# Mixer edge sums from counts and contiguous rows instead of gathers; 4, 8 and 6 steps a round; ScalarE's context loop written out

**Profile.** One profiled execution on the slowest core, in us unless ns is written; L12 is line 12 of the kernel. 1 busy time (PEld: TensorE's weight loads), 2 busy tenths in 40 slices (PEclk: granted clock), 3 DMA queues, 4 the chain that ended last, 5 costly groups with the idle time before them and its releaser, 6 DMA issues. The chain is left out here.

```text
span 6776.5 us, 116339 instructions
## 1 busy us (share of the span) xinstructions
PE 5346.1 (79%) x22570; PEld 3967.8 (59%) x22571; DVE 3862.4 (57%) x11940; ACT 2052.8 (30%) x4816; POOL 3866.4 (57%) x3575
## 2 busy tenths in 40 slices
PE   0668988799987998799878978777777358878897
PEld 0557776677766777588756767444444123335556
DVE  3645555455554555444373434777777477777563
ACT  1434444444453444433313312222222110001221
POOL 1627776377745777277740001777777148888442
PEclk7889999899998999899989989888787579999898
DMA  9536665366644666266650012999999435552001
GB/s 179 107 74 112 115 112 96 81 112 116 115 77 97 113 116 112 60 111 108 93 154 9 0 41 92 314 312 316 314 314 312 101 99 166 167 167 78 7 0 42
DMA packets 514405, 866.27 MB, mean 128 GB/s; under 512 B 73705, under 2 KB 361344, under 8 KB 514164
## 3 DMA queue, kind: packets, MB, share of 16 engines
q0 software_dynamic: 221888, 436.97, 31.4%
q1 hardware_dynamic: 292404, 428.02, 21.0%
HBM read 579.51 MB, written 285.27 MB: 128 GB/s over the span
## 5 line engine op out<-in xcount | busy, mean ns | idle before, releaser
L2019 POOL DMA_INDIRECT scores_rows<-kv_d,scores_idx x848 | 826.1, 974 | 922.1 <-ACT scores_idx L1213 655.1
L1443 POOL DMA_INDIRECT edge_sums<-both_e_comb,both_e_sidx x600 | 955.4, 1592 | 306.0 <-issue 159.4
L2069 PE MATMUL scores_qe_ps<-Q,scores_hotT 125*128 x1696 | 716.5, 513 | 274.1 <-DVE scores_prod L2082 244.8
L1429 POOL DMA_INDIRECT both_e_rows<-xn_d,both_e_didx x600 | 606.6, 1011 | 523.2 <-DVE both_e_didx L1392 288.3
L1255 POOL TENSOR_TENSOR sum_wr<-sum_rows,MK_SC 128x264 f32<-128x264 f32 x848 | 601.7, 721 | 286.1 <-DMA sum_rows<-v_steps_d 199.7
L1268 PE MATMUL sum_sums_ps<-sum_wr,sum_hot 128*125 128x264 f32 x1696 | 550.9, 423 | 152.8 <-POOL sum_wr L1255 130.7
L2069 PEld LDWEIGHTS scores_qe_ps<-Q,scores_hotT 125*128 125x128 f32 x1696 | 319.8, 235 | 487.5 <-issue 471.6
L756 PE MATMUL both_hid_ps<-both_hbT,m_W 128*128 128x250 f32 x2400 | 571.3, 381 | 6.7 <-ACT both_hbT L664 6.6
L778 PE MATMUL both_ff_ps<-m_W,both_gelu 128*125 128x256 f32 x2400 | 567.4, 379 | 0.4
L1475 PE MATMUL both_e_bank_ps<-both_e_rows,both_e_same 128*128 128x257 f32 x1200 | 383.5, 401 | 172.8 <-ACT both_e_comb L1486 170.6
L1268 PEld LDWEIGHTS sum_sums_ps<-sum_wr,sum_hot 128*125 128x125 f32 x1696 | 252.0, 187 | 451.7 <-POOL sum_wr L1255 357.5
(11 more groups left out here) (619 smaller groups left out, 10632.1 us busy)
## 6 DMA issues: line engine op xcount, KB each, us to landing
v_steps_d<-scores_rows SPq DMA_DIRECT2D x212, 528.0 KB
sum_rows<-v_steps_d SPq DMA_DIRECT2D x212, 528.0 KB, 3.5
both_e_srow<-src_tiles SPq DMA_DIRECT2D x75, 512.0 KB, 4.0
both_qin<-q_d SPq DMA_DIRECT2D x75, 250.0 KB
q_d<-both_q SPq DMA_DIRECT2D x75, 250.0 KB
scores_rows<-kv_d,scores_idx POOLq DMA_INDIRECT x848
edge_sums<-zeros SPq DMA_DIRECT2D x2, 6425.0 KB, 63.3
kv_d<-proj_kv SPq DMA_DIRECT2D x25, 507.8 KB
```

What stands on the lines that cost most here:

```text
L1429: pool.indirect_dma_start(self.rows[:, u, 0:D], None, self.G["xn_d"], bass.IndirectOffsetOnAxis(ap=self.didx[:, b, u:u + 1], axis=0)).then ...
L1443: pool.indirect_dma_start(self.acc[u % REPLICAS], bass.IndirectOffsetOnAxis(ap=self.sidx[:, b, u:u + 1], axis=0), self.comb[:, u % self.sl ...
L2019: pool.indirect_dma_start(rows[:, u, :], None, kv_d, bass.IndirectOffsetOnAxis(ap=idx[:, u // 4, u % 4:u % 4 + 1], axis=0)).then_inc(ring[ ...
L2069: pe.matmul(qe[:, u % 4, 0:D], hotT[:, u % 2, :], tile_of(Q, n[u % 4]), start=True, stop=True).then_inc(s["q_ps"], 1)
```

**Starting point.**

| | before |
|---|---|
| median of 3 runs | 6757.64 us |
| the profiled execution | 6778.21 us, span 6776.5 us |
| TensorE busy (matmul) | 5346.1 us, 79% |
| VectorE busy | 3862.4 us, 57% |
| GpSimd busy | 3866.4 us, 57% |
| ScalarE busy | 2052.8 us, 30% |
| software DMA queue | 436.97 MB, 31.4% of 16 engines |
| mean granted TensorE clock | 0.911 |

**Task.**

```python
xn = _layernorm(x, axis=-1)
edge_index = [src, dst]                 # 100000 edges, sorted by dst
agg = segment_sum(xn[edge_index[1]], edge_index[0], num_segments=6250)
cnt = segment_sum(ones, edge_index[0], num_segments=6250)
mean = agg / maximum(cnt, 1.0)[:, None]
x = x + (xn @ W1.T + b1 + mean @ W2.T + b2) + mixer(xn)   # mixer: DEPTH = 4
```

**Patch.** The edge list is read as 848 steps instead of 784 tiles, the steps that layer 1 uses already: all edges of a step have their dst in one tile of 125 nodes. The 128 gathered rows are replaced by the node tile's contiguous rows, which SyncE loads at an address read from a list. TensorE first multiplies a one-hot matrix of the dst with the matrix of equal sources, which gives counts (125 x 128); ScalarE copies them to SBUF; TensorE then multiplies the counts with the node tile's rows. Both products use one PSUM bank. The steps in a round are 4, 8 and 6. The scatter's source has a slot for every step of a round. The prelude drops two tables, and stores the list of steps. VectorE's index arithmetic for the scatter is moved to the end of its round. In the context phases ScalarE's loop over 25 pairs is written out; the other engines keep their loops.

```diff
@@ -249,7 +246,7 @@
 FIRST, LAST = -1, PAIRS + 2
 STEADY = (3, PAIRS - 2)
-EDGES_FIRST, EDGES_BOTH, EDGES_LAST = 2, 8, 6
+EDGES_FIRST, EDGES_BOTH, EDGES_LAST = 4, 8, 6
...
-            pairs(act, exp)
+            for p in range(PAIRS):
+                exp(p, p % 2)
         @block.tensor
...
             def load(p, b):
-                if after_second(p):
-                    hold(sp, s["q_turned"], p - 1)
-                sp.dma_start(qin[:, b], M["q_d"][bass.ds(p, 1)].rearrange("n p d -> (n p) d")).then_inc(s[f"q_in{b}"], 16)
+                if after_first(p):
+                    hold(sp, s["q_turned"], p)
+                sp.dma_start(qin[:], M["q_d"][bass.ds(p, 1)].rearrange("n p d -> (n p) d")).then_inc(s[f"q_in{b}"], 16)
...
                 if has_ff and pair_exists(i + 2):
                     load(i + 2, b)
                 if pair_exists(i + 2):
                     edges.source_rows(sp, i + 2) if after_first(i + 2) else None
+                if pair_exists(i + 1):
+                    edges.rows_of(sp, i + 1, range(per // 2))
                 if has_qk and pair_exists(i - 3):
                     save(i - 3, 1 - b)
+                if pair_exists(i + 1):
+                    edges.rows_of(sp, i + 1, range(per // 2, per))
             rounds(sp, body)
             if loads:
...
                 att, ff, c = has_ff and pair_exists(i + 1), has_ff and pair_exists(i - 1), has_qk and pair_exists(i - 1)
-                if pair_exists(i + 1):
-                    edges.gather_indices(v, i + 1, 1 - b)
                 if ff:
                     add_ff(i - 1)
...
+                if pair_exists(i + 1):
+                    edges.targets(v, i + 1, 1 - b)
...
                 for n in range(blocks if has_ff and here else 0):
                     block_of(i, n)
-                    if n % 2 and n // 2 < second:
-                        edges.evacuate(act, i, n // 2)
+                    if n // 2 < second:
+                        (edges.evacuate if n % 2 else edges.keep_counts)(act, i, b, n // 2)
                     if n == 3 and pair_exists(i + 1):
                         evacuate_q(i + 1)
                 if has_ff and not here and pair_exists(i + 1):
                     evacuate_q(i + 1)
                 if has_qk and pair_exists(i - 3):
                     exponentials(i - 3, 1 - b)
-                for u in range(second if has_ff else 0, per if here else 0):
-                    edges.evacuate(act, i, u)
+                if not has_ff and here:
+                    edges.evacuate(act, i, b, 0)
+                    edges.keep_counts(act, i, b, 1)
+                for u in range(second, per if has_ff and here else 0):
+                    edges.keep_counts(act, i, b, u)
+                    edges.evacuate(act, i, b, u)
                 if has_ff and pair_exists(i + 1):
                     evacuate_b(i + 1, 1 - b)
...
+                for u in range(1, per if here and not has_ff else 0):
+                    if u > 1:
+                        edges.keep_counts(act, i, b, u)
+                    edges.evacuate(act, i, b, u)
             if not has_ff:
                 act.wait_ge(s["weights"], 16 * 8)
...
-                            edges.product(pe, i, b, u)
-
-            def project(p):
+                        if n % 2 and u < per:
+                            (edges.product if n % 4 == 3 else edges.counts)(pe, i, b, u)
+
+            def project(p, which):
                 pe.wait_ge(s["c_hT"], p + 1)
-                for n, (bank, free, done) in enumerate(((bank_k, "k_copied", "k_ps"), (bank_q, "q_sub", "q_ps"))):
+                for n in which:
+                    bank, free, done = ((bank_k, "k_copied", "k_ps"), (bank_q, "q_sub", "q_ps"))[n]
...
                 if has_ff and here:
                     for n in range(blocks // 2, blocks):
                         hidden(i, b, n)
-                if not has_ff and here:
-                    for u in range(per):
-                        edges.product(pe, i, b, u)
                 if has_ff and pair_exists(i + 1):
                     attention(i + 1)
                 if has_ff and here:
                     outputs(i, b)
                 if has_ff and pair_exists(i + 1):
                     turn_b(i + 1)
+                if not has_ff and here:
+                    edges.counts(pe, i, b, 0)
                 if has_qk and pair_exists(i - 2):
-                    project(i - 2)
+                    project(i - 2, (0, 1) if has_ff else (0,))
+                if not has_ff and here:
+                    edges.product(pe, i, b, 0)
+                if not has_ff and pair_exists(i - 2):
+                    project(i - 2, (1,))
+                if not has_ff and here:
+                    edges.counts(pe, i, b, 1)
                 if has_qk and pair_exists(i - 1):
                     turn_c(i - 1)
+                for u in range(1, per if here and not has_ff else 0):
+                    if u > 1:
+                        edges.counts(pe, i, b, u)
+                    edges.product(pe, i, b, u)
             if not has_ff:
                 pe.wait_ge(s["weights"], 16 * 8)
             rounds(pe, body)
...
+            sp.wait_ge(gathered, 16 * 2 * STEP_BLOCKS)
+            sp.dma_start(G["src_steps"].rearrange("(k p) e -> p k e", p=128), got["src"][:]).then_inc(s["stepd"], 16)
+            sp.wait_ge(s["stepd"], 64)
...
     def begin(self, s, sb, ps, per, base, layers, later):
         self.s, self.per, self.base, self.layers, self.later = s, per, base, layers, later
-        self.slots = per // 2 if per > 2 else per
+        self.depth = 1 if per > 4 else 2
+        self.row = sb("e_first", [1, PAIRS * per], I32)
         self.srow = sb("e_srow", [EP, per * EP], I32)
-        self.didx, self.sidx = sb("e_didx", [EP, 2, per], I32), sb("e_sidx", [EP, 2, per], I32)
+        self.sidx = sb("e_sidx", [EP, 2, per], I32)
         self.same = sb("e_same", [EP, 2, per, EP])
+        self.hot = sb("e_hot", [EP, 2, per, TP])
         self.seen, self.tmp = sb("e_seen", [EP, per]), sb("e_tmp", [EP, per])
         self.rows = sb("e_rows", [EP, per, D + 1])
-        self.comb = sb("e_comb", [EP, self.slots, D + 1])
+        self.many = sb("e_many", [TP, EP])
+        self.comb = sb("e_comb", [EP, self.depth, per, D + 1])
         self.bank = ps("e_bank")
     def first(self, p):
@@ -1378,33 +1391,56 @@
...
-        src = self.G["src_tiles"].rearrange("t e -> (t e)")[bass.ds(self.first(p) * EP, n)]
+        src = self.G["src_steps"].rearrange("t e -> (t e)")[bass.ds(self.first(p) * EP, n)]
         sp.dma_start(self.srow[:], src.rearrange("(a n) -> a n", a=1).to_broadcast([EP, n])).then_inc(self.s["e_row"], 16)
+    def begin_rows(self, sp):
+
+        first = self.G["step_rows"].rearrange("(a k) p -> a (k p)", a=1)[:, bass.ds(self.base, PAIRS * self.per)]
+        sp.dma_start(self.row[:], first).then_inc(self.s["e_first"], 16)
+        sp.wait_ge(self.s["e_first"], 16)
+        sp.wait_ge(self.s["e_ones"], 1)
+        if not self.later:
+            sp.wait_ge(self.xn_saved, 16 * (2 * LOADS + 1))
+
+    def rows_of(self, sp, p, steps):
+
+        for k, u in enumerate(steps):
+            if k % 2 == 0:
+                regs = self.regs[:len(steps) - k]
+                sp.load(regs, self.row[0:1, bass.ds(self.per * p + u, len(regs))])
+                rows = [self.nc.s_assert_within(sp.snap(r), 0, NODES - TP,
+                                                skip_runtime_bounds_check_because="prelude() clamps the rows")
+                        for r in regs]
+            if not isinstance(p, int) or p:
+                self.hold(sp, self.s["e_mm"], self.per * (p - 1) + u + 1)
+            sp.dma_start(self.rows[:, u, 0:D], self.G["xn_d"][bass.ds(rows[k % 2], EP), :]).then_inc(self.s[f"e_in{u}"], 16)
+
     def ones(self, v):
         v.memset(self.rows[:, :, D:D + 1], 1.0).then_inc(self.s["e_ones"], 1)
-
-    def gather_indices(self, v, p, b):
-
-        if not isinstance(p, int) or p > 1:
-            v.wait_ge(self.s["e_mm"], self.per * (p - 1))
-        v.tensor_copy(self.didx[:, b, :], self.T["dst_all"][:, bass.ds(self.first(p), self.per)]
-                      ).then_inc(self.s["e_didx"], 1)
     def compare(self, v, p, b):
         T, s, per = self.T, self.s, self.per
         later = not isinstance(p, int) or p > 1
+        if later:
+            v.wait_ge(s["e_m"], per * (p - 1))
+        v.tensor_tensor(self.hot[:, b], T["nodes"][:].unsqueeze(1).to_broadcast([EP, per, TP]),
+                        T["rel"][:, bass.ds(self.first(p), per)].unsqueeze(2).to_broadcast([EP, per, TP]), ALU.is_equal
+                        ).then_inc(s["e_hot"], 1)
         v.wait_ge(s["e_row"], 16 * p + 16)
         for u in range(per):
-            if later:
-                v.wait_ge(s["e_mm"], per * (p - 2) + u + 1)
             ins = v.scalar_tensor_tensor(out=self.same[:, b, u, :], in0=self.srow[:, u * EP:(u + 1) * EP],
```

(110 more changed lines are left out.)

28 lines of the change are left out of this document (6 added, 22 removed).

**Effect.** Change in run time: +1.0%.

The kernel takes 6831.64 us (median of four runs, 6826.81 to 6837.15), against 6757.63 us before. The ratio is 1.0103, with a 95% interval of 1.0084 to 1.0122; by the medians it is slower by 74 us.

The account below looks back on a forecast made before the run. The prediction took GpSimd's queue and TensorE to bound the middle rounds almost equally. It summed its terms to -43 us, about 6713 us, and put the likeliest case at 6705 us, range 6625 to 6785 us.

Parts of the forecast that it names:

- The step of the prediction that failed: First phase: four steps instead of two, each with two TensorE-ScalarE hand-overs through one bank; round 8.55 to about 9.5 us, +25 us.
- The prediction's rival: Middle phases: the counts' copy exposes 0.4 us on TensorE in each of eight steps; about 6850 us; slower by over 0.3%: 0.14.
- What the prelude adds: Prelude: its step list is stored behind the zeros of the sums, delaying the first phase by about 7 us.
- The 8 us taken off that: Whole kernel: likeliest case put at 6705 us, not 6713, as TensorE's idle time in middle rounds may shrink further.
- The last phase: Last phase: six more products of 0.25 us make a round 20.6 us instead of 20.3, +8 us over 25 rounds.
- The middle phases: Three middle phases: eight of sixteen GpSimd transfers go, TensorE gains a product per step; 0.5 us less a round, -38 us.
- the contexts: Context phases: written out, the repeated table load on ScalarE goes, about 0.45 us for each of 100 turns, -45 us.

**Why the prediction was wrong.**

The prediction was 6705 us, with a range of 6625 to 6785 us and 0.74 for faster by over 0.3%; the kernel takes 6831.6 us.

**The main cause: in the first phase a chain of hand-overs between TensorE and ScalarE through one PSUM bank, four times a round, at a clock that falls while TensorE waits in it.** In the profiled executions prelude and first phase took 529.4 us instead of 386.2, 143 us more, which is more than the whole loss; 128 us of it lie between the first and the last of the phase's 25 updates of the keys' maximum (317.5 us against 189.7). Each step of 128 edges needs counts, a copy, a product and another copy, in turn, in the same bank; from one step's counts to the next this takes 2.1 us at 2.4 GHz, and the last two steps of a round have no other matmuls between them. TensorE waits, and the granted clock of the phase falls from 0.91 to 0.75: in one round a projection of eight records took 3.52 us at a granted clock of 0.55, and the next one 1.89 us at 1.00. A round went from 8.30 to 13.66 us. With the indirect adds taken out of the phase it stayed at 13.64 us, so the adds do not make it. With idle matmuls in the gaps the clock rose to 0.99 and the round fell to 11.52 us; with these and without the adds it was 10.94 us. With four counts in a bank of their own, one copy for all four, the products in four banks and no adds, it was 7.89 us at a clock of 1.00, with every step, row load and product still there. So, without the adds and taken in this order, the lower clock is 2.7 us of the round and the hand-overs 3.1 us more.

**The step of the prediction that failed** is the first phase: "Four steps, with two hand-overs between TensorE and ScalarE each through one bank, make it about 9.5 us: +25 us." It named the hand-overs but took the round to grow from 8.55 us (the mean of the first nine rounds) to 9.5 us for two further steps, and put the fall of the clock at nothing. The round came to 13.66 us, 5.4 us more than before in the middle of the phase.

The prediction's rival, copies of the counts that TensorE cannot hide, was the right mechanism in the wrong phase: it was priced for the middle phases, where feed-forward matmuls stand between every count and its product. In the first phase's code nothing stands between them for the last two steps of a round: behind the transposes TensorE has only counts and products, each of which waits for ScalarE. That the rival's time, about 6850 us, came close to the 6831.6 us is luck: it had the middle phases lose 120 us, and they gained 70. The trace of the kernel before held a hint that was not used. With two steps a round and no counts, TensorE already waited for ScalarE's copies of this bank, in part because the copies themselves waited for adds to land (31.3 us of such waits; waits of 185 to 385 us: total us, times, longest us):

```profile
PE first_e_bank_ps L1475 <- ACT first_e_comb L1486: 52.8, 22, 3.0
```

What the prelude adds, 7 us by the forecast, is not shown. The phase's first normalisation came at 183.5 us instead of 177.8, but in the six variants of the first phase, which share the changed prelude, it came at 174.7 to 182.7 us: one trace against another cannot show so little.

The prediction's sum has a slip that changes nothing here: its terms add up to -43 us, which gives 6714.6 us, not 6713. The 8 us taken off that to reach 6705 us had no number behind them.

**A second limit stands close behind.** With the counts and products in banks of their own and the adds in place the round was 12.42 us, at a clock of 0.85: VectorE waits for adds to land (81 us of 200) ahead of the softmax, and TensorE waits for the softmax (52 us). What the two limits cost cannot be added. Counted at the end of the first phase, of the 143 us that prelude and phase had grown, the banks alone brought back 47 us, the idle matmuls alone 57 us, taking out the adds alone nothing, and banks and no adds together 148 us. Two steps a round instead of four, with 48 steps left out of the sums, brought back 171 us: the kernel took 6672.7 us, 0.985 times the kernel before.

**The last phase was mis-sized.** The prediction added counts of about 1.5 us to TensorE's busy time of 19.1 us a round, and took its 1.2 us of idle time for slack (20.6 us a round, +8 us); the round went from 20.3 to 21.7 us. TensorE's timeline in a round of this phase shows why (start us, duration us, ..., idle before):

```profile
3200.30 0.38 PE L1493 MATMUL last_e_bank_ps<-last_e_same,last_e_hot 128*125 128x128 f32 x2
3200.51 1.01 PE L769 MATMUL last_hid_ps<-last_hbT,m_W 128*128 128x250 f32 x4
3201.36 0.60 PE L1506 MATMUL last_e_bank_ps<-last_e_rows,last_e_many 125*128 125x257 f32 x2
...
3219.27 0.59 PE L741 MATMUL last_psT_ps<-ident,last_hb 125*128 125x125 f32 x4
3221.06 1.11 PE L769 MATMUL last_hid_ps<-last_hbT,m_W 128*128 128x250 f32 x4 [1.19 <-ACT last_hbT L667]
```

Its matmuls stand back to back, with one wait of 1.19 us a round for the transposed rows, there before too (29.2 us in 25 rounds). So all of the six counts (0.21 to 0.25 us each from their start to the next matmul's, about 1.4 us together) lengthen the round: +34 us. The idle time of a busy engine is no slack when it is one dependence that stays.

**The middle phases and the contexts were right in direction.** With the gathers gone TensorE is busy for 98% of the middle rounds. The time between updates went from 27.4 to 26.2 us in most rounds, -70 us over three phases where -38 was forecast. TensorE's waits for ScalarE's copies of the second product (170.6 us before), which had themselves waited for adds to land, went too. Two parts of the change could have done this, fewer transfers on GpSimd and a slot of the scatter's source for every step, and no run separates them. The contexts gained 12 to 14 us each, -52 us against -45: the written-out loop loads its table once a context. ScalarE's line of the exponentials after the change (min/median/max ns, first and last start in us):

```profile
L404 ACT ACT_TABLE_LOAD  x4: 1283/1283/1283, 529.5 to 2810.5; - x4
```

Four loads instead of 48, by the occurrences of ScalarE's line in the two traces. The Trainium skill, "ScalarE: Activation LUTs", section "What ACT_TABLE_LOAD costs", gives about 1283 ns for the load; the trace agrees, with 1283 ns.

Within a round of the first phase the granted clock goes back and forth, 0.55 in the first projection, 1.00 in the second and 0.50 in the last step, and with idle matmuls in the gaps it is 0.99 over the phase. The Trainium skill, "TensorE: Matmul & The Clock Gate", section "A second HAM failure mode: psum-queue depth-cycling", tells of another kernel, with bf16 products that cycle through PSUM banks, where TensorE's short idle times between groups of matmuls make the clock go back and forth. The trace agrees, though here the products are f32 and pass through one bank.

**What to carry to other kernels.**

A two-product scheme with a copy between is as cheap as its neighbours make it: count how many independent matmuls the code's order puts between a product and the next use of its bank, phase by phase, and price a step with none at its whole chain (2.1 us here at the higher clock, 3.0 us at the lower), not at its matmul time. Where a wait on another engine leaves TensorE idle, price the work after it at the lower clock too: this was 2.7 us of a 13.6 us round here. When one limit is taken away, look at once for the one just behind it: here hand-overs and adds had to go together before four steps fitted in 7.9 us.

**What the runs showed of the hardware that was not expected.**

Idle matmuls that nothing reads shortened the first phase by 57 us: its granted clock rose from 0.75 to 0.99 and its round fell from 13.66 to 11.52 us, though TensorE had 467 more records in 18 rounds. Taking out the adds left the slow round as it was (13.64 us) but made it even: rounds of 13.5 to 13.7 us, where with the adds they went from 12.7 to 14.6 us.
